# First attention: value products grouped by four key steps, six exponential buffers, second values' tile moved

## The edit

The products of four steps are issued together at every fourth step, and in the first query group they come behind the second score matmul of the next step, not ahead of it. ACT keeps six exponential buffers (`PR`), not four. `vals`, which holds the values of the second attention before they are moved to their place, is cut out of the area that the first attention uses, where it had a tensor of its own; that area grows from 7936 to 9216 words of a partition.

```diff
-        area1 = shared("area1", 7936)
+        area1 = shared("area1", 9216)
...
-        PR = 4
+        PR = 6
         prob0 = cut(PR * G0 * GN).rearrange("p (r n) -> p r n", r=PR)
...
         sboth = cut(2 * NM).rearrange("p (r n) -> p r n", r=2)
+        vals = cut(NT * NR).rearrange("p (t n) -> p t n", t=NT)
...
-        vals = sb("vals", [P, NT, NR])
...
         SB = KV0 * NK
+        PV_STEPS = 4
...
                 else:
                     if step + 1 < NST:
                         scores0(step + 1, 0)
-                    if step >= 2 and step % 2 == 0:
-                        products(step - 2)
-                        products(step - 1)
                     if step + 1 < SB:
                         scores0(step + 1, 1)
+                    if step >= PV_STEPS and step % PV_STEPS == 0:
+                        for n in range(step - PV_STEPS, step):
+                            products(n)
```

## The program it belongs to

```python
scores = jnp.einsum('bshd,bthd->bhst', q, k) * scale
attn = jax.nn.softmax(scores, axis=-1)
out = jnp.einsum('bhst,bthd->bshd', attn, v)
out = out.reshape(b, s, HIDDEN)
return out @ Wo
```

## Baseline

| | |
|---|---|
| time, median of 3 runs | 190.1 us (189.94 to 207.68) |
| the profiled execution's own time | 189.86 us |
| its span on the slowest core | 188.1 us (all cores: 186.7 to 188.1) |
| mean granted TensorE clock | 1.000 (one core 0.998) |
| busy: PE / DVE / POOL / ACT | 175.5 / 151.9 / 111.5 / 101.6 us |
| score matmuls (L744) | 96, 27.7 us busy |
| value products (L757) | 512 instructions, 22.3 us busy |
| exponentials (L1304) | 96, 42.2 us busy |

### One profiled run, no edit

One profiled execution on the slowest core, in us unless ns is written; L12 is line 12 of the kernel. 1 busy time (PEld: TensorE's weight loads), 2 busy tenths in 40 slices (PEclk: granted clock), 3 DMA queues, 4 the chain that ended last, 5 costly groups with the idle time before them and its releaser, 6 DMA issues.

```text
span 188.1 us, 4521 instructions; the slowest of 8 cores (186.7 to 188.1 us)
## 1 busy us (share of the span) xinstructions
PE 175.5 (93%) x1697; PEld 105.4 (56%) x1697; DVE 151.9 (81%) x324; ACT 101.6 (54%) x234; POOL 111.5 (59%) x122
## 2 busy tenths in 40 slices
PE   7989977999999998999999999999999897999994
PEld 2447732454545544445555554765555676888772
DVE  6599879978797876579788898639999999887674
ACT  2147764579899769868484824333305322434440
POOL 6388410099999999960543629987376774613200
DMA  4829999999400000000000000221000220000001
GB/s 108 223 53 256 263 280 331 321 299 336 149 0 3 2 0 3 0 0 3 0 3 0 5 0 0 52 44 21 17 0 10 48 47 2 0 3 0 0 0 56
DMA packets 13684, 13.83 MB, mean 74 GB/s; under 512 B 5632, under 2 KB 12000, under 8 KB 13408
## 3 DMA queue, kind: packets, MB, share of 16 engines
q1 hardware_dynamic: 12960, 13.03, 24.9%
q10 hardware_dynamic: 704, 0.52, 1.1%
HBM read 12.24 MB, written 0.26 MB: 66 GB/s over the span
## 4 chain that ended last, share of the span: by engine, by line
POOL 28%; DVE 25%; PE 25%; issue 6%; ACT 1%; POOLq 0%; DVEq 0%; ACTq 0%
POOL work L1917 6%; POOL t L1915 6%; POOL t L1919 5%; PE psum L822 4%; PE psum L789 3%; PE psum L938 3%; PE psum L757 3%; DVE mneg L1520 3%; PE psum L744 2%; DVE area L1675 2%; DVE area L1673 2%; DVE mneg L1596 2%; DVE area L1653 2%; POOL area L1924 2%; PE psum L698 2%
## 5 line engine op out<-in xcount | busy, mean ns | idle before, releaser
L1304 ACT ACTIVATE area<-psum 128x320 f32<-128x320 f32 (+1 forms) x96 | 42.2, 496 | 9.9 <-PE psum L744 8.5
L1596 DVE TENSOR_REDUCE mneg<-psum 128x1 f16<-128x1024 f32 x31 | 37.1, 1220 | 9.5 <-PE psum L698 9.5
L744 PE MATMUL psum<-area 128*128 128x320 f16 (+1 forms) x96 | 27.7, 330 | 0.7 <-ACT area L1304 0.4
L757 PE MATMUL psum<-area 128*32 128x160 f32 (+1 forms) x512 | 22.3, 292 | 0.1
L698 PE MATMUL psum<-area 128*128 128x512 f16 x62 | 18.5, 381 | 0.2 <-DVE mneg L1520 0.2
L1915 POOL TENSOR_SCALAR t<-area,thr 128x1408 f16<-128x1408 f32 (+2 forms) x4 | 12.1, 3034 | 10.2 <-DVE thr L1531 10.1
L757 PEld LDWEIGHTS psum<-area 128*32 128x32 f32 x512 | 12.7, 109 | 9.2 <-issue 5.9
L744 PEld LDWEIGHTS psum<-area 128*128 128x128 f16 x96 | 9.0, 97 | 15.6 <-ACT area L1304 8.2
L1932 POOL TENSOR_TENSOR area<-area 128x512 f32<-128x512 f32 (+1 forms) x11 | 13.9, 1268 | 6.2 <-DVE area L1653 5.0
L938 PE MATMUL psum<-wo_s,area 128*128 128x256 f32 x64 | 15.1, 381 | 0.2 <-ACT area L1349 0.2
L515 POOL TENSOR_TENSOR area<-area 128x512 f32<-128x512 f32 x8 | 8.4, 1048 | 11.6 <-DVE area L1689 11.6
(11 more groups left out here) (154 smaller groups left out, 412.8 us busy)
## 6 DMA issues: line engine op xcount, KB each, us to landing
wq_s<-wq SPq DMA_DIRECT2D x1, 2048.0 KB, 12.2
area<-f1w SPq DMA_DIRECT2D x2, 1024.0 KB, 19.5
wo_s<-wo SPq DMA_DIRECT2D x1, 2048.0 KB, 23.6
area<-w SPq DMA_DIRECT2D x2, 704.0 KB, 8.3
area<-x_in SPq DMA_DIRECT2D x4, 256.0 KB, 7.5
area<-vals SPq DMA_DIRECT2D x32, 32.0 KB, 1.9
area<-w SPq DMA_DIRECT2D x1, 640.0 KB, 10.8
wk_s<-wk SPq DMA_DIRECT2D x1, 512.0 KB, 8.2
```

What stands on the lines that cost most here:

```text
L744: MM(bank(score_bank(step, part))[:, 0:heads * group_size(step)], KT[:, j, kt * P:(kt + 1) * P], q, start=True, stop=True).then_inc(st_rea ...
L757: last = MM(psum[QD * h:QD * h + QD, 7, 0:n], V0[:, kt, GJ[r][1], :], prob0[:, step % PR, h * n:(h + 1) * n], start=(kt == 0), stop=(kt == ...
L1304: act.activation(prob0[:, step % PR, part * n:(part + 1) * n], bank(score_bank(step, part))[:, 0:n], ACT.Exp, scale=float(D0) ** -0.5).the ...
L1596: dve.tensor_reduce(mneg[:, which:which + 1], psum[:, b:b + 2, :], AX.XY, ALU.max, negate=True).then_inc(max_done, 1)
```

## Measured

The edit cost 1.9% of the run time.

The changed kernel takes 193.6 us (median of 4 runs, 193.57 to 193.76) where the kernel before takes 190.0 us: the ratio is 1.0191, 95% interval 1.0178 to 1.0204, so it is slower by 3.6 us. The forecast was 189.3 us. The profiled execution's span on the slowest core is 191.8 us (all cores 190.9 to 191.8), against 188.1 us; the granted clock is 0.998 to 1.000.

The account below looks back on a forecast made before the run. The attention was taken as bound by waits over POOL's work up to 83 us, DVE to 89 us, then mostly PE's queue. The sum was 190.1 - 0.8 = 189.3 us, between 188.0 and 190.8 us.

Parts of the forecast that it names:

- The saving: Attention, switches between score matmuls and products: 32 batches turned into 16 gain PE 16 x 0.25 = 4.0 us.
- buy nothing: PE already waits at 83.74 us for the layer norm's tile, which POOL holds back: Attention up to 83 us: ten of the saved batches, some 2.5 us, give no gain.
- the two extra buffers prevent ACT from stalling with the larger batches: ACT's exponential buffers in the attention: the two added ones prevent stalls and give nothing by themselves.
- I count 0.8 us as kept: Behind 89 us: ten batches become five, 1.25 us on the path, of which 0.8 us stays after other waits.
- The other side: Four places behind 83 us: maxima, feed-forward matmuls and head sums up to 0.57 us later, saving lost, giving 191.1 us.

## Afterwards

### Why the prediction was wrong

**The main cause.** The batches of four in the first query group made the kernel slower. (The attention has eight head sums; the fourth ends the first group of queries, the eighth the second, and the time of a sum, counted from the first exponential, tells how late a kernel is.) PE runs its queue in order; a pair of products holds it for 0.68 us and a batch of four for 1.22 us, with 160 queries. While it runs, ACT gets no score matmul and DVE no new maximum, and in the steps without products PE is soon through and waits for them in its turn, since ACT is fed through three score banks and DVE through two pairs of banks. PE's idle time in the attention rose from 1.86 to 5.36 us. With the batch of four kept but put back ahead of the second score matmul, the kernel still took 193.65 us against 190.3 us of the kernel before in the same runs, and 3.09 of the 3.75 us that the full change loses up to the fourth head's sum were there. With batches of four in the second query group only it took 190.5 us, and with the buffers and the moved tile alone 190.3 us, ratio 0.9988.

**Where in the group.** With pairs behind the second score matmul, the first group is 1.60 us late. Making the batch at each head's end a four adds 1.50 us, making the one at mid-head a four adds 0.71 us, and both together 2.15 us. That the head's end costs more is explained, as far as the traces tell, by ACT's copy of the head's sum: with a pair the first head's sum is ready when ACT comes to it, with a four ACT stands there for 0.45 us, with the next head's exponentials behind it.

**What became of the 3.75 us.** By the fifth head's sum 0.59 us came on top, by the sixth's 0.79 us fell away, at a wait for the layer norm that the kernel before has and the changed one has not, and 0.17 us came by the eighth's. That is 3.72 us at the attention's end, and 3.6 us in the measured time. That the end has almost the same as the first group is chance: the 0.59 and the 0.17 us stand where the second group's batches of four run. In a kernel with no other batches of four these were late by 0.76 us at the fifth head's sum, lost 0.61 us of it at the same wait, and ended 0.32 us late.

**The saving was there.** The prediction said that halving the number of switches between score matmuls and products frees 4.0 us of PE, 0.25 us at each of 16 batches. The products' busy time fell by 22.3 - 19.0 = 3.3 us. The starts of the instructions say much the same: two pairs hold PE for 1.36 us and one four for 1.22 us, and one start of products less saves about 0.1 us more, so some 0.24 us for each batch. This part of the mechanism was right and its size near. PE's busy time in the attention stayed at 72.1 to 72.2 us even so. That fits its records: a score matmul of 320 columns is recorded with 0.31 us and followed by the next after 0.13 to 0.15 us, so that records overlap less where PE stands and waits. The Trainium skill, in TensorEngine Tiling (Array Packing), Key Properties, says that a change of the tiling mode drains the engine; it gives no time. The trace agrees so far that the weight loads idle for 0.23 us ahead of a batch and for 0.20 us behind it, in either kernel.

**The step that failed, first: up to 83 us the savings "buy nothing: PE already waits at 83.74 us for the layer norm's tile, which POOL holds back".** From this I concluded only that the saving buys nothing there, and took the stretch as safe against a loss. But a wait at the end of a stretch covers a delay within it no further than its own length. PE waited there for 0.32 us, and DVE, ahead of it, for 0.93 and 0.44 us. The two lines of the kernel before, and the one of the changed kernel (start us, us, engine, line, instruction, idle before):

```profile
82.42 0.41 DVE L362 TENSOR_SCALAR xn<-x,mv,rstd 128x256 f32<-128x256 f32 x1 [0.93 <-POOL rstd L353]
83.28 0.40 DVE L362 TENSOR_SCALAR xn<-x,mv,rstd 32x256 f32<-32x256 f32 x1 [0.44 <-POOL rstd L353]
85.25 0.72 DVE L362 TENSOR_SCALAR xn<-x,mv,rstd 128x256 f32<-128x256 f32 x2
```

In the changed kernel DVE no longer waits for POOL. With pairs behind, 1.60 us were lost up to the fourth head's sum, and by the sixth's 0.86 us of them were taken up; of the full change's loss 0.79 us were. The rest went to the end.

**The step that failed, second: "the two extra buffers prevent ACT from stalling with the larger batches".** They hold exponentials that are done, for PE, and in neither kernel's trace does an exponential wait for products to free a buffer. What ACT lacks during a batch is input, and the three score banks that hold it were not changed. In the first group ACT's waits for score matmuls rose from 1.9 to 4.7 us and for the heads' products from 1.4 to 3.8 us; PE's weight loads waited 2.7 us for DVE's maxima, where it had been 0.3 us.

**The step that failed, third: "I count 0.8 us as kept".** The prediction put 1.25 us of saving on the path behind 89 us and kept 0.8 us of it. Nothing was kept: from the sixth to the eighth head's sum the changed kernel lost another 0.17 us, and so did the kernel with fours in the second group only. The sums of the busy times there, of the kernel before from 89 to 114 us and of the changed kernel 3.6 us later:

```profile
sum 25.00, PE 24.72 PEld 14.21 DVE 21.70 ACT 13.61 POOL 11.86; mean PE 12.36 PEld 7.11 DVE 10.85 ACT 6.80 POOL 5.93
sum 25.00, PE 23.99 PEld 14.51 DVE 20.98 ACT 13.82 POOL 11.62; mean PE 12.00 PEld 7.25 DVE 10.49 ACT 6.91 POOL 5.81
```

PE stood 1.01 us and not 0.28 us, so what the fewer switches gave went into waiting. Maxima and exponentials, under 2% each of the chain of waits in that part before, are 10% and 9% of it now; that these waits come from the longer batches there fits this, but was not tried by itself.

**The other side was named, at the wrong place.** The strongest way to a slower kernel was that maxima and sums come up to 0.57 us later. That is what happened: the batch of four is 0.54 us longer than a pair, and ACT stands 0.45 us at the first head's sum. But the prediction counted it only at four places behind 83 us, against a saving there, and gave 191.1 us. It falls on the path in the first group, and the saving of PE does not stand against it, as PE spends it waiting.

**A theory that fell on the way.** I first took it for the whole mechanism that ACT runs dry when two score matmuls stand too far apart. With a score matmul put inside the first group's batches of four their longest distance fell from 1.91 to 1.37 us, and the kernel was no faster: 0.65 us later than the full change at the fourth head's sum, and 195.9 us in all, a part of which is one core at a clock of 0.99. Nor is it one engine's speed: with half the columns left out of the first group's exponentials the kernel took 192.4 us, and with half the keys left out of its row maxima 192.9 us. Each gives back a part (1.57 and 0.98 us of the 3.75 us by the fourth head's sum). How the rest divides is open: both shortened together, and a head's sum placed later in ACT's queue, were not tried.

### What to carry to other kernels

Between engines that feed each other through two or three banks, the length of one uninterrupted batch in an in-order queue can count more than the total work: compare it with what the others hold in their banks, and look at what stands in their queues right behind the thing that the batch delays. An engine that waits at the end of a stretch has no slack within it but that wait's length, so weigh a loss against that wait before calling the stretch covered. And a part of a change that costs nothing alone can cost in the full change, when it was hidden by a wait that another part uses up; the times at which each head is done, read from the trace, show it where the total times do not.

### What the runs showed of the hardware

- One more switch from full-width score matmuls to the 32-column products and back cost about 0.24 us: two pairs hold PE for 2 x 0.68 = 1.36 us and one batch of four for 1.22 us, so 0.14 us, and the products begin 0.22 to 0.24 us after a score matmul of 320 columns, where such matmuls follow each other 0.13 to 0.15 us apart, so about 0.1 us more. One score matmul put inside each of the first group's batches, at 7 places, made the group 0.65 us longer.
- A single exponential of 128x320 is recorded with 0.43 to 0.45 us, but six in a row took 2.10 us, with starts 0.33 us apart. ACT's rate has to be read from rows of several, as its records overlap.
- Halving a maximum's columns from 1024 to 512 took it from 1.23 to 0.69 us, and halving an exponential's from 320 to 160 took six in a row from 2.10 to 1.65 us: neither halves.
